# Score columns beside the value columns in two projections, adjacency recoding and head weights inside a product, mean rows and weight waits moved

**Profiler page.** How to read it: one execution, slowest core, us unless ns; L and a number is a source line. 1 busy time by engine, 2 the same in 40 slices (tenths; PEclk the granted TensorE clock), 3 DMA queues, 4 the chain that set the end, 5 groups by cost and what they waited for, 6 DMA issues and landing times. The chain is left out here.

```text
span 1585.7 us, 36786 instructions
## 1 busy us (share of the span) xinstructions
PE 1409.6 (89%) x15478; PEld 1049.7 (66%) x15478; DVE 1061.1 (67%) x1552; ACT 862.7 (54%) x827; POOL 268.9 (17%) x338
## 2 busy tenths in 40 slices
PE   6995899999998886999899889978659999999598
PEld 3545899999998332444344434445359999999586
DVE  4348999999994574566512232156589999998673
ACT  1348999999992473223311101122298888883153
POOL 3630000000000232444400000057600000000033
PEclk9997999999999898999999999989879999999799
DMA  8610110111000334434200022200100000000223
GB/s 163 89 60 28 55 56 29 56 56 53 33 30 3 119 106 146 158 135 159 94 0 1 0 95 78 74 8 0 56 27 28 28 28 28 28 2 2 68 85 101
DMA packets 32287, 93.76 MB, mean 59 GB/s; under 512 B 3680, under 2 KB 4576, under 8 KB 26976
## 3 DMA queue, kind: packets, MB, share of 16 engines
q1 hardware_dynamic: 26448, 66.47, 12.3%
q0 software_dynamic: 5696, 25.17, 6.4%
HBM read 87.03 MB, written 17.17 MB: 66 GB/s over the span
## 5 line engine op out<-in xcount | busy, mean ns | idle before, releaser
L841 PE MATMUL att_ps_sums<-att_parts,all_ring 128*128 128x132 f16 x4096 | 366.1, 222 | 22.8 <-DVE att_minus L759 16.0
L841 PEld LDWEIGHTS att_ps_sums<-att_parts,all_ring 128*128 128x128 fp8e4 x4096 | 364.1, 98 | 23.9 <-issue 23.5
L848 PE MATMUL att_ps_sums<-att_minus,all_adj 128*128 128x66 f16 x4096 | 365.8, 193 | 0.0
L848 PEld LDWEIGHTS att_ps_sums<-att_minus,all_adj 128*128 128x128 fp8e4 x4096 | 363.0, 98 | 0.0
L662 ACT ACTIVATE all_ring<-keep_s_wide,keep_step_bias 128x2048 fp8e4<-128x2048 f32 x165 | 316.3, 2025 | 2.3 <-PE att_ps_sums L848 2.3
L923 ACT ACTIVATE all_ring<-keep_s_wide,keep_step_bias 128x2048 fp8e5<-128x2048 f32 x119 | 228.2, 1989 | 0.7 <-PEq L465 0.7
L1099 PE MATMUL att_ps_sums<-att_parts_a,all_ring 128*128 128x195 bf16 x2048 | 179.3, 249 | 21.8 <-DVE att_parts_a L1019 21.0
L1099 PEld LDWEIGHTS att_ps_sums<-att_parts_a,all_ring 128*128 128x128 fp8e5 x2048 | 177.4, 98 | 22.5 <-DVE att_parts_a L1019 21.3
L729 DVE TENSOR_TENSOR all_ring<-all_ring,all_adj 128x2048 int32<-128x2048 int32 x64 | 146.1, 2284 | 6.3 <-ACT all_ring L662 6.2
L1099 PE MATMUL att_ps_sums<-att_parts_b,all_ring 128*128 128x130 f16 x2048 | 124.5, 220 | 10.4 <-DVE all_ring L992 10.1
L1099 PEld LDWEIGHTS att_ps_sums<-att_parts_b,all_ring 128*128 128x128 fp8e5 x2048 | 120.0, 97 | 14.1 <-DVE all_ring L992 14.1
(11 more groups left out here) (191 smaller groups left out, 2100.8 us busy)
## 6 DMA issues: line engine op xcount, KB each, us to landing
keep_s_wide<-s_rows SPq DMA_DIRECT2D x24, 1024.0 KB, 4.6
lin_adj_rows<-in_adj POOLq DMA_DIRECT2D x16, 1024.0 KB, 5.3
all_ring<-in_x SPq DMA_DIRECT2D x16, 256.0 KB, 7.5
all_adj<-in_adj_t POOLq DMA_DIRECT2D x4, 1024.0 KB, 32.7
out_x<-in_x SPq DMA_DIRECT2D x16, 256.0 KB, 2.8
after_l<-out_x SPq DMA_DIRECT2D x16, 256.0 KB, 2.8
lin_x<-after_l SPq DMA_DIRECT2D x16, 256.0 KB, 2.8
after_l<-lin_x SPq DMA_DIRECT2D x16, 256.0 KB, 2.8
```

The lines of the kernel that those rows point to most:

```text
L841: nc.tensor.matmul(out[:, 0:width], mask[p][:, j, near].bitcast(F8), parts[u][:, j, 0:width], start=(opens_bank and q == 0), stop=(j == T ...
L848: mm = nc.tensor.matmul(out[:, side:2 * side], rest_of, b_terms, start=False, stop=(j == T - 1), skip_group_check=True)
```

**Starting point.**

| what | before |
|---|---|
| time, median of 3 runs | 1587.0 us (1586.17 to 1587.96) |
| the profiled execution | 1587.23 us, span 1585.7 us, mean granted TensorE clock 0.952 |
| TensorE busy | 1409.6 us (89%) |
| VectorE, ScalarE, GpSimd busy | 1061.1, 862.7, 268.9 us |
| first projection, first to last value matmul | 12.3 to 97.8 us |
| second projection, the same | 1040.3 to 1135.6 us |
| perceptron, its first instruction to the end | 1484.1 to 1585.7 us |

**Task.**

```python
def _L0_gnn_ref(x, adj, W_seq, a1, a2, W_out, b_out):      # 16 heads
    seq = (x @ W_seq).reshape(N, H, DH)
    score1 = jnp.einsum('nhd,d->hn', seq, a1)
    score2 = jnp.einsum('nhd,d->hn', seq, a2)
    ...  # masked softmax over neighbours, product with seq, W_out, elu
def _L1_gnn_ref(features, adj, W, b):
    agg = adj @ features
    ...
def _L2_gnn_ref(x, Coefficient2, A):
    ...
    y = Coefficient2 @ adj      # adj here: normalised (A + A.T) / 2 + I
    y = y @ x
def _L3_gnn_ref(x, adj, W, a1, a2, W1, b1, W2, b2, W3, b3, W4, b4):   # 8 heads
    Wh = jnp.einsum('nf,hfd->hnd', x, W)
    e_src = jnp.einsum('hnd,hd->hn', Wh, a1)
    e_dst = jnp.einsum('hnd,hd->hn', Wh, a2)
    e = jax.nn.leaky_relu(e_src[:, :, None] + e_dst[:, None, :], ALPHA)
    e = jnp.where(adj[None] > 0, e, NEG)
    att = jax.nn.softmax(e, axis=-1)
    h = jax.nn.elu(jnp.einsum('hnm,hmd->hnd', att, Wh))
    enc = jnp.transpose(h, (1, 0, 2)).reshape(x.shape[0], -1)
    out = jax.nn.relu(enc @ W1.T + b1)
    out = jax.nn.relu(out @ W2.T + b2)
    out = jax.nn.relu(out @ W3.T + b3)
    return out @ W4.T + b4
h = jnp.maximum(_layernorm(x, axis=-1), 0.0)
x = x + _L0_gnn_ref(h, ...)      # and so for layers 1, 2 and 3
```

**Change tried.** The weight tile becomes two halves of 256 value columns, each followed by `heads` score columns, so one matmul makes values and scores together, in two PSUM banks per tile. The adjacency recoding moves from the second projection into the second product, where the head weights are made in four steps in tiles 2 to 5. The mean rows move from the perceptron into the first steps of layer 3, and the perceptron's engines wait for each weight where it is first read.

```diff
-def head_weights(nc, dve, w, a12, wa, terms, heads, wa_step, wa_ready):
-    for s in range(2):
+def head_weights_step(nc, dve, w, a12, terms, heads, wa_step, wa_ready, n):
+    HALF = D // 2
+    s = n // 2
+    if n % 2 == 0:
         if s:
             dve.wait_ge(wa_ready, s)
-        nc.vector.tensor_tensor(terms, w, a12[:, s:s + 1, :].broadcast_to([P, KT, D]), ALU.mult).then_inc(wa_step, 1)
+        nc.vector.tensor_tensor(terms.rearrange("p k (s n) -> p k s n", s=2), w[:, :, :, 0:HALF],
+                                a12[:, s:s + 1, :].rearrange("p o (s n) -> p o s n", s=2)
+                                .broadcast_to([P, KT, 2, HALF]), ALU.mult).then_inc(wa_step, 1)
+    else:
         dve.wait_ge(wa_step, s + 1)
-        nc.vector.tensor_reduce(wa[:, :, s * heads:(s + 1) * heads], ...
+        nc.vector.tensor_reduce(w[:, :, s, HALF:HALF + heads], terms.rearrange("p k (h d) -> p k h d", h=heads), AX_X,
+                                ALU.add).then_inc(wa_ready, 1)

 def load_head_weights(sp, w, w_dram, a12, a12_dram, w_loaded):
-    sp.dma_start(w, w_dram.rearrange("(k p) n -> p k n", p=P)).then_inc(w_loaded, 16)
+    for s in range(2):
+        half = slice(s * D // 2, (s + 1) * D // 2)
+        sp.dma_start(w[:, :, s, 0:D // 2], w_dram[:, half].rearrange("(k p) n -> p k n", p=P)).then_inc(w_loaded, 16)
...
 def build_projection(...)
-        ps_v = [m.ps(f"ps_v{p}", [P, D]) for p in range(2)]
-        ps_s = [m.ps(f"ps_s{p}", [P, 512]) for p in range(2)]
+        ps_v = [m.ps(f"ps_v{p}", [P, 2, 512]) for p in range(2)]
...
                 def out(t, pair, par):
                     dve.wait_ge(projected, t + 1)
-                    nc.vector.tensor_copy(values[:, t, :, 0:dh],
-                                          ps_v[par][:].rearrange("p (h d) -> p h d", h=heads))
+                    nc.vector.tensor_copy(values[:, t, :, 0:dh].rearrange("p (s h) d -> p s h d", s=2),
+                                          ps_v[par][:, :, 0:HALF].rearrange("p s (h d) -> p s h d", d=dh))
...
-                staged_tiles(dve, (0, stats), (1, weights_by_head), (2, out),
-                             *([(2, recode)] if adj_bits is not None else []))
+                staged_tiles(dve, (0, stats), (1, weights_by_head), (2, out))
...
                 def project(t, pair, par):
...
+                    first = x_src is not None and isinstance(t, int) and t == 0
+                    width = HALF if first else HALF + heads
                     for k in range(KT):
-                        nc.tensor.matmul(ps_v[par][:], ht[par][:, k, :], w[:, k, :],
-                                         start=(k == 0), stop=(k == KT - 1))
...
-                    for k in range(KT):
-                        mm = nc.tensor.matmul(ps_s[par][:, 0:2 * heads], ht[par][:, k, :], wa[:, k, :],
-                                              start=(k == 0), stop=(k == KT - 1))
+                        for s in range(2):
+                            mm = nc.tensor.matmul(ps_v[par][:, s, 0:width], ht[par][:, k, :], w[:, k, s, 0:width],
+                                                  start=(k == 0), stop=(k == KT - 1))
+                    if first:
...
 def build_first_steps(..., means=None):
             def _(pool):
+                if means is not None:
+                    nc.gpsimd.memset(over_n[:], 1.0 / N).then_inc(over_n_set, 1)
...
             def _(pe):
+                if means is not None:
+                    pe.wait_ge(over_n_set, 1)
+                    for s in range(2):
+                        nc.tensor.matmul(ps_mean[s][:, 0:half * (D // heads + 1)], over_n[:],
+                                         value_sum[:, s * half:(s + 1) * half, :].rearrange("p h c -> p (h c)"),
+                                         start=True, stop=True).then_inc(means_summed, 1)
...
             def _(dve):
+                if means is not None:
+                    for s in range(2):
+                        dve.wait_ge(means_summed, s + 1)
+                        nc.vector.tensor_copy(mean_rows..., ps_mean[s]...)
...
 def build_second_product(...)
-                dve.wait_ge(w_loaded, 32)
-                head_weights(nc, dve, w, a12, wa, wa_terms, heads, wa_step, wa_ready)
-                staged_tiles(dve, (0, residual))
+                def recode(t, pair, par):
+                    bits = adj_words[:, :, bass.ts(t, P // 4)]
+                    nc.vector.scalar_tensor_tensor(out=bits, in0=bits, scalar=1, in1=bits, op0=ALU.logical_shift_left,
+                                                   op1=ALU.bitwise_or).then_inc(recoded, 1)
+                    dve.wait_ge(recoded, t + 1)
+                    nc.vector.scalar_tensor_tensor(out=bits, in0=bits, scalar=1, in1=bits, op0=ALU.logical_shift_right,
+                                                   op1=ALU.bitwise_or)
+                def weights_by_head(t, pair, par):
+                    if t == 2:
+                        dve.wait_ge(w_loaded, 48)
+                    if 2 <= t < 6:
+                        head_weights_step(nc, dve, w, a12, wa_terms, heads, wa_step, wa_ready, t - 2)
+                unrolled_tiles((0, residual), (0, recode), (0, weights_by_head))

 def build_perceptron(...)                       # sync engine: order of the loads
-                for w, dram in ((w1, w1_dram), (w2, w2_dram), (w3, w3_dram), (w4, w4_dram)):
-                    sp.dma_start(w[:], dram.rearrange("(k p) n -> p k n", p=P)).then_inc(w_loaded, 16)
+                sp.dma_start(w1[:], w1_dram.rearrange("(k p) n -> p k n", p=P)).then_inc(w_loaded[0], 16)
                 for b, dram in ((b1, b1_dram), (b2, b2_dram), (b3, b3_dram)):
-                    sp.dma_start(b[:], dram).then_inc(w_loaded, 16)
-                sp.dma_start(b4[:], b4_dram.unsqueeze(0).broadcast_to([P, D])).then_inc(w_loaded, 16)
+                    sp.dma_start(b[:], dram).then_inc(biases_loaded, 16)
+                for n, w, dram in ((1, w2, w2_dram), (2, w3, w3_dram), (3, w4, w4_dram)):
+                    sp.dma_start(w[:], dram.rearrange("(k p) n -> p k n", p=P)).then_inc(w_loaded[n], 16)
+                sp.dma_start(b4[:], b4_dram.unsqueeze(0).broadcast_to([P, D])).then_inc(b4_loaded, 16)
...
-                pool.wait_ge(w_loaded, 16 * 8)
+                pool.wait_ge(b4_loaded, 16)
...
                 def layer(n, ps, w, src, src_ready, kts, mts, free, lag_free):
                     def emit(t, pair, par):
+                        if isinstance(t, int) and t == 0:
+                            pe.wait_ge(w_loaded[n - 1], 16)
...
-                pe.wait_ge(over_n_set, 1)
-                for ps, s in ((ps_2, 0), (ps_3, half)):
-                    nc.tensor.matmul(ps[:, 0:half * (dh + 1)], over_n[:], ...
-                pe.wait_ge(w_loaded, 16 * 8)
...
                 def relu(n, ps, dst, b, mts):
                     def emit(t, pair, par):
+                        if isinstance(t, int) and t == 0:
+                            act.wait_ge(biases_loaded, 48)
...
-                act.wait_ge(w_loaded, 16 * 8)
...
-                nc.vector.memset(over_n[:], 1.0 / N).then_inc(over_n_set, 1)
-                dve.wait_ge(means_summed, 2)
-                for ps, s in ((ps_2, 0), (ps_3, half)):
-                    op = nc.vector.tensor_copy(mean_rows..., ps...)
-                dve.wait_ge(means_ready, 1)
```

More of the change, by code:

```diff
@@ L230, in build_constants @@
     return m.sems
-def head_weights(nc, dve, w, a12, wa, terms, heads, wa_step, wa_ready):
-    for s in range(2):
+def head_weights_step(nc, dve, w, a12, terms, heads, wa_step, wa_ready, n):
+    HALF = D // 2
+    s = n // 2
+    if n % 2 == 0:
         if s:
             dve.wait_ge(wa_ready, s)
-        nc.vector.tensor_tensor(terms, w, a12[:, s:s + 1, :].broadcast_to([P, KT, D]), ALU.mult).then_inc(wa_step, 1)
+        nc.vector.tensor_tensor(terms.rearrange("p k (s n) -> p k s n", s=2), w[:, :, :, 0:HALF],
+                                a12[:, s:s + 1, :].rearrange("p o (s n) -> p o s n", s=2)
+                                .broadcast_to([P, KT, 2, HALF]), ALU.mult).then_inc(wa_step, 1)
+    else:
         dve.wait_ge(wa_step, s + 1)
-        nc.vector.tensor_reduce(wa[:, :, s * heads:(s + 1) * heads],
-                                terms.rearrange("p k (h d) -> p k h d", h=heads), AX_X, ALU.add).then_inc(wa_ready, 1)
+        nc.vector.tensor_reduce(w[:, :, s, HALF:HALF + heads], terms.rearrange("p k (h d) -> p k h d", h=heads), AX_X,
+                                ALU.add).then_inc(wa_ready, 1)
 def load_head_weights(sp, w, w_dram, a12, a12_dram, w_loaded):
-    sp.dma_start(w, w_dram.rearrange("(k p) n -> p k n", p=P)).then_inc(w_loaded, 16)
+    for s in range(2):
+        half = slice(s * D // 2, (s + 1) * D // 2)
+        sp.dma_start(w[:, :, s, 0:D // 2], w_dram[:, half].rearrange("(k p) n -> p k n", p=P)).then_inc(w_loaded, 16)
     sp.dma_start(a12, a12_dram.unsqueeze(0).broadcast_to([P, 2, D])).then_inc(w_loaded, 16)
```

(96 more changed lines are left out.)

1 line of the change is left out of this document (removed).

**Forecast.** The prediction took TensorE to hold the pace, or nearly, in both projections. Gains of 10 (first projection), 17 (second projection), 5 (second product) and 6.5 (perceptron) sum to 38.5 us, so 1548 us; range 1537 to 1560.

**After the run.** Faster: a run takes 2.8% less time than it did.

The changed kernel takes 1541.89 us (median of 4 runs, 1540.67 to 1542.37) against 1586.79 us: ratio 0.9718, 95% interval 0.9706 to 0.973. The profiled execution spans 1540.8 us, 44.9 us less.

| mark in the trace | before, us | after, us | lead |
|---|---|---|---|
| first projection, last turning of scores | 100.1 | 91.3 | 8.8 |
| VectorE starts the first attention | 129.8 | 122.8 | 7.0 |
| second product, first matmul | 911.3 | 903.8 | 7.5 |
| second projection, first value matmul | 1040.3 | 1026.0 | 14.3 |
| second projection, last value matmul | 1135.6 | 1097.4 | 38.2 |

A forecast was written before the change was run, and what follows sets the result against it.

The forecast's parts named there:

- Second projection, forecast 17 us: Second projection: with the recoding off VectorE and the separate score passes gone, a gain of 17 us.
- the new limit: Second projection: GpSimd becomes the limit after the change, taken at 4.9 us a tile.
- the price of a GpSimd tile: Second projection: about 4.3 us of GpSimd work a tile plus gaps, taken as 4.9 us.
- The old 6.0 us a tile: Second projection before the change: 96 us for 16 tiles, 6.0 us each.
- the old pace: Both projections before the change: TensorE holds the pace or nearly so; 6.0 us a tile in the second.
- The forecast's reason: Second projection: recoding on VectorE delayed the next tile's statistics; its second half alone took 1.54 us in one tile.
- First projection, forecast 10 us: First projection: a tile falls from 5.35 us to about 4.7, some 10 us in 16 tiles.
- 5.35 us a tile: First projection: the time of a tile before the change, expected to fall to about 4.7 us.
- Doubled weight loads, the feared way to a slower kernel: Both projections: 16 loads of 0.107 us a tile not hidden behind 264 columns, about 1595 us; chance of slower 0.03.
- Second product, forecast 5 us: Second product: head weights spread out cost nothing, recoding of about 1.4 us a tile is hidden; gain 5 us.
- The 5.0 us wait: Second product before the change: TensorE waits 5.0 us for the first eviction behind the head weights.
- Perceptron, forecast 6.5 us: Perceptron: without the wait for the last bias load and the mean rows ahead, the pipeline starts about 6.5 us sooner.

**Why the prediction was nearly right, and where it was short.**

The forecast was 1548 us with a range of 1537 to 1560; 1541.9 us came. The gain was 44.9 us where 38.5 were summed. The main cause is the second projection, 23.9 us: a steady tile there fell from 6.2 us to 4.60, because TensorE lost its separate score passes, GpSimd no longer waits for late statistics, and GpSimd's additions no longer run beside the recoding, which made them slower.

- **Second projection, forecast 17 us: measured 23.9.** The forecast had GpSimd as the new limit, at 4.9 us a tile. The limit was right: GpSimd waits for no other engine after the change, and with only its value sum left out the kernel gained another 6.6 us (1535.3 us), while tiles came at TensorE's pace of 4.2 us. The step that failed is the price of a GpSimd tile, 4.3 us of work plus 0.6 us of gaps. Measured were 4.60 us: 4.34 of work and 0.26 of gaps. That the work came out so near was luck. The 4.3 is GpSimd's busy time in the old stretch divided by 16 tiles, but the stretch holds only 13 to 15 of each of its five operations, and a tile there took 4.87 us beside the recoding. The old 6.0 us a tile was a little low in the same way; steady tiles took 6.2. Nor did TensorE hold the old pace, as the forecast had it: with only the recoding moved out it was busy throughout, at 4.8 us a tile.
- **What the recoding cost there.** The forecast's reason was that it delays the next tile's statistics. Before the change it did: GpSimd waited 22.3 us in 85 for them. Once the scores are fused, that is not what it costs. With the recoding alone put back, 14.8 us were lost (1556.7 us). Issued instead behind the next statistics, which then end 2 us before GpSimd asks for them, nearly as much was lost (1556.0 us). The recoding slows GpSimd: the value sum took 1.74 us beside it and 1.29 us without, the reciprocal root 0.99 and 0.55 us, and these two differences are the whole 0.89 us by which a tile was longer. When the sum was left out of that kernel, 15.9 us came back with all the recoding in place (1540.0 us), 14.1 of them in this stage. What the recoding still costs there, 4.7 us against the kernel with the sum left out and the recoding moved, is a slow root (0.94 us) and again some waiting for statistics.
- **The two parts overlap.** The value matmuls of this projection span 95.3 us before, 76.5 with only the recoding moved out of it, 83.1 with only the scores fused, and 71.4 with both. The parts alone give 18.8 and 12.2 us; together 23.9, not 31.0. Whichever goes first uncovers the next limit: TensorE at 4.8 us a tile, or GpSimd at 5.5.
- **First projection, forecast 10 us: measured 8.8, of which 7.0 reach the attention.** The forecast took 5.35 us a tile before by dividing the whole stretch by 16. Steady tiles were 4.83 us; the rest was the first tile's wait for the score weights, which the change keeps. They are 4.32 us now (4.21 and 4.43 in turn). Then ScalarE waited 4.29 us instead of 2.52 for the score rows, which took 1.8 us of the lead away. In the six kernels with fused scores this wait was anything from 2.7 to 4.6 us, so these 1.8 us are not shown to come from the change; their cause stays open. With the scores apart again, the attention started 7.2 us later.
- **Doubled weight loads, the feared way to a slower kernel:** they are hidden. Sixteen passes of 264 columns take 3.73 us, 0.22 us from one to the next, as summed. (For this case the forecast gave 1595 us; its own terms, 0.9 us more in 16 tiles and the 11.5 us gained elsewhere, come to about 1590.)
- **Second product, forecast 5 us: measured 6.8.** The 5.0 us wait was right. Behind such a wait TensorE ran at the lower of its two clocks for a while: with the head weights put back in front, the wait of 3.8 us cost 5.7 us, and ten microseconds there had a granted clock of 0.83 instead of 1.00. The recoding was hidden, as forecast: two instructions of 0.69 us a tile, with TensorE busy throughout.
- **Perceptron, forecast 6.5 us: measured 6.7.** Right in size. From the end of the first steps to the last output tile the kernel took 434.2 us before, 433.8 with only the mean rows moved, and 427.6 when the single wait for eight loads and the old order of the loads went too. So the mean rows' 3.2 us had been spent in the shadow of that wait, and moving them gave 0.4 us while it stood. The new waits with the mean rows left in the perceptron were not tried; how much of the 6.2 us needs both parts is open. In the first steps the mean rows cost nothing, the lead being 38.2 us ahead of and behind them.

**What to carry to other kernels.**

When work moves off an engine that is not the limit, look at what ran beside it: compare the mean time of the same instruction with and without its neighbour, and price the next limit by the undisturbed time. Two parts that relieve the same stage need not add (18.8 and 12.2 us gave 23.9 here); measure each alone and both. Count what a stretch really holds, its first tile, its steady tiles and how many of each operation, before dividing it by the number of tiles. A wait in front of TensorE can cost more than its own length: here 3.8 us cost 5.7, because eight matmuls behind it ran at half the pace.

**What the runs showed of the hardware.**

VectorE and GpSimd gained next to nothing from running these additions and bit operations at once. In one tile with the recoding behind the statistics, two recoding instructions, the value sum and a reciprocal root ran beside each other from 1054.12 to 1057.22 us, 3.10 us; alone they take 0.68, 0.69, 1.29 and 0.55 us, 3.21 us together. The recoding has two inputs, both from the same tile in SBUF. The Trainium skill, page "GPSIMD Engine Reference", section "Key points", says that GpSimd shares its SBUF interfaces with VectorE and that VectorE's instructions with two SBUF inputs contend with it; the trace agrees, with 1285 ns for the value sum alone and 1739 beside the recoding.

Score passes of 16 columns came every 0.11 us before the change (seven loads in 0.86 us, the last one's 0.19 us included). Fused passes of 264 columns come every 0.22 us with one load each, and value passes of 512 columns came every 0.43 us, so the fused ones go by their columns and their loads are hidden. The Trainium skill, page "TensorE: Matmul & The Clock Gate", section "LDWEIGHTS (loading the stationary operand)", puts a load's time at its columns over 1.2, in ns, an estimate of 107 ns for 128 columns by that page; the trace agrees, with 0.11 us from one score pass to the next.
